# Block 0 of a metaformer layer: VectorE takes a row maximum and one low half ahead of the second piece of a difference of V's quadrants

## The chip, the cores and the metric

The kernel runs on the eight cores of one Trainium2 chip. Each core computes two of the sixteen batches and talks to no other core. The time is device microseconds of the slowest core, so a change counts only as far as it moves the core that ends last. One more execution was recorded by the hardware profiler; it has a time of its own and a record of every instruction on each core.

Engines: TensorE (PE, matrix products), VectorE (DVE), ScalarE (ACT), GpSimd (POOL), and SyncE (SP), which issues the transfers here.

## The reference

The part that matters here is the spatial attention of the convolution. For a batch b, with the layer's input after a temporal attention in `x_tat`:

```python
prod_s = einsum('bnt,btm->bnm', lhs_s, rhs_s)
S = einsum('nm,bmv->bnv', Vs, sigmoid(prod_s + bs))      # 1024 x 1024 by 1024 x 1024
S = softmax(S, axis=1)
rhs_c = einsum('kij,bij,bift->kbjft', cheb, S, x_tat)    # three masks cheb, K = 3
out = relu(einsum('kbjft,kfo->bjot', rhs_c, Theta))
```

The result is added to x; a layer norm over the tokens, a dense layer and a small mixture of low-rank experts follow. All of it is fp32 in the reference. The kernel splits each operand of its large products into a high and a low fp16 half and adds three products (high by high, high by low, low by high).

## The kernel before, in words

The 1024 rows of the product with `Vs` are worked in eight blocks of 128 columns of S (q = 0 to 7), each for two batches; a block and a batch are a unit. In blocks 1 to 7 the product is done by a Strassen-like scheme of seven half-size products instead of eight. This scheme needs four combinations of V's four quadrants (B11, B12, B21, B22, each in two pieces, h = 0 and 1), and these are made once, while block 0 runs with the eight plain products. The stretch of block 0 is the place of this change. What runs there at once:

- TensorE (line 1640) makes the sixteen tiles of y, the masked operand: y(0) to y(15), of 12 matmuls each. Between them it runs the plain products (line 1716, `plain_product(0)` to `(7)`, 12 matmuls each) and small products for the next block's sigmoid (line 1658). Tile y(n) waits until the low half of tile n - 2 has been made, since it takes its bank.
- ScalarE writes the high half of each tile (`y_high(n)`, line 1276), and the high half of each new combination of V (`v_high(8)` to `(15)`, line 1249). `v_high(8 + m)` waits for the (m + 1)-th piece of a combination.
- VectorE writes the low half of each tile (`y_low(n)`, line 765), makes the eight pieces of combinations (`v_combine(i, h)`, lines 656 and 658), adds bs for block 1 (`add_bs`, line 775), takes row maxima of the logits (`row_max`, line 939) and maxima of cheb (`ch_max`, line 885).
- GpSimd makes the low halves of the new combinations (`v_low_sum(8)` to `(15)`, line 466), in order. Each reads two operands from SBUF, and waits for its `v_high`.

`v_combine(i, h)` in lines 656 and 658 has two SBUF operands too, of 128 x 1024 fp32. `y_low`, `add_bs` and `row_max` read one of their operands, or their only one, from PSUM.

The order on each engine is written out by hand; there is no scheduler. A `link` makes VectorE wait for the end of the instruction before it goes on. `row_max(0, BA, 0)` waits for the second plain product; its value is used in the shift of the first softmax, well after this place (line 970). The names in the groups of rows: POOL line 466 is `v_low_sum`, DVE line 658 is `v_combine(0, 1)`, `(1, 0)`, ... as far as `(2, 1)`, and line 765 is `y_low`.

Of the kernel before, what the change touches and what calls it, by code (L numbers as in the profile page):

```python
# [49 lines left out]
def metaformer_program(nc, a, out):  # L50
    f32, f16, i32, u32 = mybir.dt.float32, mybir.dt.float16, mybir.dt.int32, mybir.dt.uint32
    ALU, ACT, AX = mybir.AluOpType, mybir.ActivationFunctionType, mybir.AxisListType

    def wait(eng, sem, value):

        if value > 0:
            eng.wait_ge(sem, value)

    root = ExitStack()
    with root:  # L60
# [208 lines left out]
        def y_bank(n):  # L269

            return bank[:, 0:2] if n < Y_EARLY and n % 2 == 0 else p_c if n % 2 else p_d
# [49 lines left out]
        B11, B12, B21, B22 = range(4)  # L321
# [41 lines left out]
        with nc.Block() as block:  # L363
# [250 lines left out]
            def _(dve):  # L614
                links = {}

                def link(ins, name="chain"):

                    links[name] = links.get(name, 0) + 1
                    ins.then_inc(s[name], 1)  # L620
                    dve.wait_ge(s[name], links[name])
# [28 lines left out]
                def v_combine(i, h, dst, other, op, fresh):  # L650

                    wait(dve, s["vc"], 2 * i + h)
                    dve.wait_ge(s["vs"], (1 + h, 3 + h, 3 + h, 3 + h)[i])
                    to, by = vstage[:, dst, 2 * h:2 * h + 2], vstage[:, other, 2 * h:2 * h + 2]
                    if fresh:
                        done = nc.vector.scalar_tensor_tensor(to, to, vsc[:, 0:1], by, ALU.mult, op)  # L656
                    else:
                        done = nc.vector.tensor_tensor(to, by if op == ALU.add else to, to if op == ALU.add else by, op)  # L658
                    done.then_inc(s["vc"], 1)
# [102 lines left out]
                def y_low(n):  # L762
                    b, t = n // NT, n % NT
                    dve.wait_ge(s["yh"], n + 1)
                    nc.vector.scalar_tensor_tensor(yx[:, b, t, 1].rearrange("p (h c) -> p h c", h=2), y_bank(n)[:, :, 0:KC // 2],  # L765
                                                   Y_UP / (X_UP * K_UP), yx[:, b, t, 0].rearrange("p (h c) -> p h c", h=2),
                                                   ALU.mult, ALU.subtract).then_inc(s["yl"], 1)
# [114 lines left out]
                def ch_max(q, k):  # L882
                    dve.wait_ge(s_ch[k], 16 * q + 16)
                    wait(dve, s["chsum"], q)
                    nc.vector.tensor_reduce(chm[:, k:k + 1], ch_of(q, k), AX.XY, ALU.max, apply_absolute_value=True).then_inc(s["chmax"], 1)  # L885
# [51 lines left out]
                def row_max(i, bank_, at):  # L937

                    link(nc.vector.tensor_reduce(mx[:, at:at + 1], p_l[:, bank_], AX.X, ALU.max))  # L939
# [13 lines left out]
                add_bs(1, 0, 0)  # L953
                y_low(7)
                ch_max(0, 2)
                v_combine(1, 1, B12, B11, ALU.subtract, False)
                y_low(8)
                dve.wait_ge(s["mm"], 2)
                row_max(0, BA, 0)
                v_combine(2, 0, B11, B22, ALU.add, False)  # L960
                y_low(9)
                add_bs(1, 0, 1)
# [244 lines left out]
            def _(act):  # L1207
# [44 lines left out]
                def v_scaled(i, src):  # L1252

                    act.wait_ge(s["vl"], 2 * [b for _, b in V_SPLIT].index(src) + 2)
                    for h in range(2):
                        tile = vstage[:, src, 2 * h:2 * h + 2]
                        nc.scalar.activation(tile, tile, ACT.Copy, scale=vsc[:, 0:1]).then_inc(s["vs"], 1)
# [762 lines left out]
```

## Time and profile before

| | |
|---|---|
| median of 3 runs | 392.24 us (390.77 to 392.64) |
| the profiled execution's own time | 391.47 us |
| its span, slowest core (core 3) | 389.7 us |
| spans of the eight cores | 386.4 to 389.7 us |
| PE busy | 371.4 us (95%) |
| DVE busy | 333.1 us (85%) |
| ACT busy | 228.6 us (59%) |
| POOL busy | 212.0 us (54%) |

The busy shares are averages over the whole program. The stretch of this change lies between 57 and 90 us, and there the shares are others. The page's line of forty slices (9.74 us each) shows it: in the seventh and eighth slices DVE is at 9 tenths, PE falls to 7 tenths in the seventh, and the granted TensorE clock falls to 8 tenths in the eighth.

```profile
PE   8999897999999999999999999999999999889995
DVE  2789999989898898989989889997989996986832
POOL 3003317883915912950790492099959996797100
PEclk9999999899999999999999999999999999999999
```

### The profile page before, as it was taken

The numbers are of one execution on the slowest core, as the hardware profiler recorded it, in microseconds if no ns is written. First come the engines' busy times: TensorE is split into PE (matmuls) and PEld (weight loads), VectorE is DVE, ScalarE is ACT, GpSimd is POOL, SyncE is SP. The second block draws the span as 40 slices with busy tenths as digits, with TensorE's granted clock in tenths as the row PEclk, the third lists the DMA queues.
The fourth block names the chain that finished last, engine by engine and source line by source line (L and its number), as shares of the span: only waits on it lengthen the run. The fifth ranks groups of instructions, "written<-read, shape, count | busy, mean of one in ns | idle before, by whom it ended". The sixth has DMA issues, their size and how long they took to land.

```text
span 389.7 us, 7950 instructions; the slowest of 8 cores (386.4 to 389.7 us)
## 1 busy us (share of the span) xinstructions
PE 371.4 (95%) x3078; PEld 267.8 (69%) x3078; DVE 333.1 (85%) x581; ACT 228.6 (59%) x321; POOL 212.0 (54%) x169
## 2 busy tenths in 40 slices
PE   8999897999999999999999999999999999889995
PEld 6666554556648846855874884686488457879995
DVE  2789999989898898989989889997989996986832
ACT  3699997576618536742761863575185569765500
POOL 3003317883915912950790492099959996797100
PEclk9999999899999999999999999999999999999999
DMA  8960103005311161081144106013230494000102
GB/s 202 325 206 21 54 2 108 2 4 159 108 56 56 64 209 53 3 209 62 56 117 154 56 22 181 13 42 98 65 110 2 113 311 135 3 3 2 63 22 82
DMA packets 11068, 34.57 MB, mean 89 GB/s; under 512 B 1086, under 2 KB 3774, under 8 KB 10518
## 3 DMA queue, kind: packets, MB, share of 16 engines
q1 hardware_dynamic: 11030, 34.05, 28.9%
q8 instruction: 25, 0.41, 0.4%
q14 instruction: 13, 0.11, 0.1%
HBM read 32.28 MB, written 1.57 MB: 87 GB/s over the span
## 4 chain that ended last, share of the span: by engine, by line
PE 55%; DVE 17%; issue 6%; ACT 2%; POOL 1%; DVEq 0%; ACTq 0%; POOLq 0%
PE bank L1698 24%; PE bank L1736 17%; PE bank L1915 8%; DVE main_arena L830 4%; PE bank L1725 3%; DVE main_arena L826 2%; DVE ch_max L885 2%; PE bank L1658 1%; DVE main_arena L658 1%; DVE yx_arena L765 1%; DVE main_arena L775 1%; DVE main_arena L656 1%; DVE mx L939 1%; POOL main_arena L485 1%; ACT main_arena L1369 1%
## 5 line engine op out<-in xcount | busy, mean ns | idle before, releaser
L1698 PE MATMUL bank<-vt_arena,main_arena 128*128 128x512 f16 x588 | 132.1, 379 | 0.0
L474 POOL TENSOR_TENSOR main_arena<-main_arena 128x512 f16<-128x512 f32 x53 | 68.7, 1319 | 96.5 <-ACT main_arena L1333 79.2
L1736 PE MATMUL bank<-yx_arena,main_arena 128*128 128x192 f16 x1152 | 99.8, 246 | 2.7 <-DVE main_arena L830 1.3
L1736 PEld LDWEIGHTS bank<-yx_arena,main_arena 128*128 128x128 f16 x1152 | 95.4, 98 | 5.6 <-DVE main_arena L830 2.4
L1698 PEld LDWEIGHTS bank<-vt_arena,main_arena 128*128 128x128 f16 x588 | 56.7, 98 | 62.0
L830 DVE TENSOR_TENSOR main_arena<-main_arena 128x1024 f16<-128x1024 f32 x47 | 69.6, 1483 | 3.6 <-ACT main_arena L1369 3.6
L826 DVE SCALAR_TENSOR_TENSOR main_arena<-ch_arena,ch_scale,bank 128x1024 f32<-128x1024 f32 x46 | 57.4, 1278 | 13.2 <-PE bank L1725 11.5
L1369 ACT ACTIVATE main_arena<-main_arena 128x1024 f16<-128x1024 f32 x48 | 50.4, 1053 | 26.4 <-DVE main_arena L826 25.4
L1317 ACT ACTIVATE main_arena<-main_arena 128x1024 f32<-128x1024 f32 x15 | 15.7, 1049 | 42.1 <-DVE main_arena L775 42.0
L1333 ACT ACTIVATE main_arena<-main_arena 128x512 f16<-128x512 f32 x51 | 29.5, 619 | 14.1 <-POOL main_arena L488 12.8
L1915 PE MATMUL bank<-vt_arena 128*128 128x192 f16 x384 | 33.3, 246 | 1.6 <-DVE vt_arena L354 1.3
L1915 PEld LDWEIGHTS bank<-vt_arena 128*128 128x128 f16 x384 | 31.5, 98 | 2.2 <-issue 2.2
L1640 PE MATMUL bank<-yx_arena,ch_arena 96*128 96x288 f16 x192 | 25.9, 288 | 3.8 <-DVE yx_arena L765 3.4
L885 DVE TENSOR_REDUCE ch_max<-ch_arena 128x1 f32<-128x1024 f32 x23 | 27.8, 1208 | 0.3 <-DMA ch_arena<-in_cheb 0.3
L1640 PEld LDWEIGHTS bank<-yx_arena,ch_arena 96*128 96x128 f16 x192 | 18.2, 98 | 10.0 <-DVE yx_arena L765 3.9
L1716 PE MATMUL bank<-vt_arena,main_arena 128*128 128x512 f16 x96 | 23.4, 396 | 1.3 <-issue 0.7
L775 DVE SCALAR_TENSOR_TENSOR main_arena<-bank,fac,main_arena 128x512 f32<-128x512 f32 x32 | 23.6, 741 | 0.0
L466 POOL TENSOR_TENSOR vt_arena<-main_arena,vt_arena 128x1024 f16<-128x1024 f32 x8 | 20.5, 2577 | 5.4 <-ACT vt_arena L1249 5.4
L359 POOL TENSOR_TENSOR yx_arena<-main_arena,ch_arena 96x576 f32<-96x576 f32 x2 | 3.2, 1617 | 29.8 <-DVE main_arena L759 29.8
L1552 PE MATMUL bank<-ones_over_n 128*128 128x256 f16 x135 | 18.4, 293 | 1.1 <-POOL amax L449 1.0
L1716 PEld LDWEIGHTS bank<-vt_arena,main_arena 128*128 128x128 f16 x96 | 9.7, 103 | 12.8 <-issue 3.9
L1376 ACT ACTIVATE row_arena<-bank,nmx,fac 128x1024 f32<-128x1024 f32 x9 | 10.9, 1206 | 12.7 <-DVE nmx L872 12.7
(296 smaller groups left out, 562.9 us busy)
## 6 DMA issues: line engine op xcount, KB each, us to landing
ch_arena<-in_cheb SPq DMA_DIRECT2D x23, 512.0 KB, 4.9
main_arena<-in_vst SPq DMA_DIRECT2D x4, 1024.0 KB, 16.0
main_arena<-in_bs SPq DMA_DIRECT2D x8, 512.0 KB, 4.0
ch_arena<-in_wt SPq DMA_DIRECT2D x8, 512.0 KB, 4.8
main_arena<-in_wt SPq DMA_DIRECT2D x4, 1024.0 KB, 10.2
out<-ch_arena SPq DMA_DIRECT2D x8, 192.0 KB, 2.5
x<-in_x SPq DMA_DIRECT2D x2, 384.0 KB, 5.3
x<-in_x SPq DMA_DIRECT2D x1, 768.0 KB, 8.2
```

The source lines that it names most:

```text
L474: nc.gpsimd.tensor_tensor(sig[q % 2][:, SIG_AT[f], 1], src, sig[q % 2][:, SIG_AT[f], 0], ALU.subtract).then_inc(s["lo"], 1)
L775: nc.vector.scalar_tensor_tensor(z[:, i, h], src, fac[:, 0:1], bst[:, 4 * h:4 * h + 4, :].rearrange("p t v -> p (t v)"), ALU.mult, ALU.add ...
L826: nc.vector.scalar_tensor_tensor(pk[:, k % 2], ch_of(n // 2, k), chs[:, (n // 2) % 2, 0:1], p_ct, ALU.mult, ALU.mult).then_inc(s["pk"], 1)
L830: nc.vector.tensor_tensor(pkx[:, 1, k], pk[:, k % 2], pkx[:, 0, k], ALU.subtract).then_inc(s["pkl"], 1)
L885: nc.vector.tensor_reduce(chm[:, k:k + 1], ch_of(q, k), AX.XY, ALU.max, apply_absolute_value=True).then_inc(s["chmax"], 1)
L1333: nc.scalar.activation(sig[q % 2][:, SIG_AT[f], 0], src, ACT.Copy).then_inc(s["hi"], 1)
L1369: nc.scalar.activation(pkx[:, 0, k], pk[:, k % 2], ACT.Copy).then_inc(s["pkh"], 1)
L1640: last = nc.tensor.matmul(y_bank(n)[:, c, 0:KC // 2], xt[:, b, w, half, t * P:(t + 1) * P], kx[b][:, m, half, c * (KC // 2):(c + 1) * (KC ...
L1698: last = nc.tensor.matmul(p_l[:, b], sig[q % 2][:, SIG_AT[f], w, t * P:(t + 1) * P], vt[:, v, x, t], start=(start and t == 0 and w == 0 an ...
L1716: last = nc.tensor.matmul(p_l[:, b], sig[0][:, SIG_AT[f], w, t * P:(t + 1) * P], vt[:, v, x, t], start=(start and t == 0 and w == 0 and x ...
L1736: last = nc.tensor.matmul(p_d[:, i, 0:C], pkx[:, w, k, t], yx[:, i, t, m, k * C:(k + 1) * C], start=(t == 0 and k == 0 and w == 0 and m == 0),
L1915: nc.tensor.matmul(o_bank(j)[:, i], wx(2 * j + i)[:, w, c], zx[:, m, c, b * C:(b + 1) * C], start=(c == 0 and i == 0 and w == 0 and m == 0 ...
```

## The change

In block 0, VectorE's list held the second piece of B12 - B11 (`v_combine(1, 1)`), then the low half of y(8), then the wait for the second plain product and the row maximum. Now the wait and the row maximum come first, then the low half of y(8), then the piece.

```diff
                 add_bs(1, 0, 0)
                 y_low(7)
                 ch_max(0, 2)
-                v_combine(1, 1, B12, B11, ALU.subtract, False)
-                y_low(8)
                 dve.wait_ge(s["mm"], 2)
                 row_max(0, BA, 0)
+                y_low(8)
+                v_combine(1, 1, B12, B11, ALU.subtract, False)
                 v_combine(2, 0, B11, B22, ALU.add, False)
                 y_low(9)
                 add_bs(1, 0, 1)
```

VectorE's instructions in block 0, from `y_low(7)` to `add_bs(1, 0, 1)`. Line 658 is a piece of a combination, line 765 a low half of y, line 939 the row maximum, line 885 the maximum of a cheb mask:

```order
 L765 SCALAR_TENSOR_TENSOR yx_arena<-bank,yx_arena 128x576
 L885 TENSOR_REDUCE ch_max<-row_arena 128x1
-L658 TENSOR_TENSOR main_arena<-main_arena 128x1024
-L765 SCALAR_TENSOR_TENSOR yx_arena<-bank,yx_arena 128x576
 L939 TENSOR_REDUCE mx<-bank 128x1
-L658 TENSOR_TENSOR main_arena<-main_arena 128x1024
+L765 SCALAR_TENSOR_TENSOR yx_arena<-bank,yx_arena 128x576
+L658 TENSOR_TENSOR main_arena<-main_arena 128x1024 x2
 L765 SCALAR_TENSOR_TENSOR yx_arena<-bank,yx_arena 128x576
 L775 SCALAR_TENSOR_TENSOR main_arena<-bank,fac,main_arena 128x512
```

The two pieces of line 658, which had a low half and the row maximum between them, now stand one behind the other. No instruction is added or taken away, and the orders of the four other queues are the same.

## Rows read from the trace of the kernel before

**Rows 1.** Spans and mean granted clock of three of the cores.

```profile
core 0: 389.2 us, clock 1.000
...
core 2: 388.6 us, clock 1.000
core 3: 389.7 us, clock 0.996
```

**Rows 2.** Busy time by stretch, core 3: us, PE, PEld, DVE, ACT, POOL, clock, DMA.

```profile
57.00:85.00 28.00, 24.56 (x163) 15.32 (x161) 27.77 (x28) 19.65 (x25) 22.64 (x10) 0.94 0.12 38
70.00:72.00 2.00, 2.00 (x7) 0.85 (x6) 2.00 (x3) 1.34 (x2) 2.00 (x1) 0.50 0.00 0
```

**Rows 3.** Timeline of DVE, core 3: start, duration, what (count), idle before it.

```profile
64.73 3.17 DVE L658 TENSOR_TENSOR main_arena<-main_arena 128x1024 f32<-128x1024 f32 x1
67.83 0.74 DVE L765 SCALAR_TENSOR_TENSOR yx_arena<-bank,yx_arena 128x576 f16<-128x576 f32 x1
68.49 0.68 DVE L939 TENSOR_REDUCE mx<-bank 128x1 f32<-128x512 f32 x1
69.20 1.77 DVE L658 TENSOR_TENSOR main_arena<-main_arena 128x1024 f32<-128x1024 f32 x1
70.89 0.74 DVE L765 SCALAR_TENSOR_TENSOR yx_arena<-bank,yx_arena 128x576 f16<-128x576 f32 x1
```

**Rows 4.** Timeline of POOL in the same stretch, core 3.

```profile
64.70 2.12 POOL L466 TENSOR_TENSOR vt_arena<-main_arena,vt_arena 128x1024 f16<-128x1024 f32 x1
...
66.78 3.11 POOL L466 TENSOR_TENSOR vt_arena<-main_arena,vt_arena 128x1024 f16<-128x1024 f32 x1
```

**Rows 5.** Timeline of DVE in the same part of the program, core 0.

```profile
65.43 1.21 DVE L658 TENSOR_TENSOR main_arena<-main_arena 128x1024 f32<-128x1024 f32 x1
...
67.95 1.76 DVE L658 TENSOR_TENSOR main_arena<-main_arena 128x1024 f32<-128x1024 f32 x1
69.63 0.74 DVE L765 SCALAR_TENSOR_TENSOR yx_arena<-bank,yx_arena 128x576 f16<-128x576 f32 x1
```

**Rows 6.** Timeline of POOL there, core 0.

```profile
65.41 3.22 POOL L466 TENSOR_TENSOR vt_arena<-main_arena,vt_arena 128x1024 f16<-128x1024 f32 x1
```

**Rows 7.** Timeline of DVE, core 7: `v_combine(1, 1)`.

```profile
64.79 1.22 DVE L658 TENSOR_TENSOR main_arena<-main_arena 128x1024 f32<-128x1024 f32 x1
```

**Rows 8.** Timeline of DVE, core 3, earlier: the second of two `v_low` in a row.

```profile
46.51 2.18 DVE L647 SCALAR_TENSOR_TENSOR vt_arena<-main_arena,v_scale,vt_arena 128x1024 f16<-128x1024 f32 x1
```

**Rows 9.** Timeline of POOL beside it, core 3.

```profile
45.81 1.80 POOL L474 TENSOR_TENSOR main_arena<-main_arena 128x512 f16<-128x512 f32 x1 [3.30 <-ACT main_arena L1342]
```

**Rows 10.** Timeline of DVE, core 2: `y_low(9)` and `y_low(13)`.

```profile
71.25 0.74 DVE L765 SCALAR_TENSOR_TENSOR yx_arena<-bank,yx_arena 128x576 f16<-128x576 f32 x1
...
82.93 0.74 DVE L765 SCALAR_TENSOR_TENSOR yx_arena<-bank,yx_arena 128x576 f16<-128x576 f32 x1
```

**Rows 11.** Timeline of DVE, core 3: `v_combine(3, 1)` and `y_low(13)`.

```profile
78.72 2.22 DVE L656 SCALAR_TENSOR_TENSOR main_arena<-main_arena,v_scale 128x1024 f32<-128x1024 f32 x1
...
83.31 0.74 DVE L765 SCALAR_TENSOR_TENSOR yx_arena<-bank,yx_arena 128x576 f16<-128x576 f32 x1
```

**Rows 12.** Timeline of DVE, core 0: `y_low(13)`.

```profile
81.31 0.74 DVE L765 SCALAR_TENSOR_TENSOR yx_arena<-bank,yx_arena 128x576 f16<-128x576 f32 x1
```

**Rows 13.** Timeline of PE, core 3: y(10), `plain_product(4)`, and y(15).

```profile
68.63 1.99 PE L1640 MATMUL bank<-yx_arena,ch_arena 96*128 96x288 f16 x12 [2.80 <-DVE yx_arena L765]
70.41 4.13 PE L1716 MATMUL bank<-vt_arena,main_arena 128*128 128x512 f16 x12
...
84.11 1.64 PE L1640 MATMUL bank<-yx_arena,ch_arena 96*128 96x288 f16 x12 [0.64 <-DVE yx_arena L765]
```

**Rows 14.** Timeline of PE, core 2: y(10) and `plain_product(4)`.

```profile
68.98 1.65 PE L1640 MATMUL bank<-yx_arena,ch_arena 96*128 96x288 f16 x12 [2.80 <-DVE yx_arena L765]
70.47 2.76 PE L1716 MATMUL bank<-vt_arena,main_arena 128*128 128x512 f16 x12
```

**Rows 15.** Timeline of ACT, core 3: the second softmax of block 0.

```profile
95.02 1.21 ACT L1376 ACTIVATE row_arena<-bank,nmx,fac 128x1024 f32<-128x1024 f32 x1 [1.20 <-DVE nmx L872]
```

## The prediction

> **What bounds the kernel now.** I read the spans first, then busy time by stretch, then the timelines of VectorE and GpSimd at the place of the change, on more than one core, and last TensorE's. The spans say which core counts: core 3, with 389.7 us, closely followed by core 0 with 389.2 [rows 1]. Core 3's span leaves 391.47 - 389.7 = 1.8 us outside it in the profiled execution. The profiled time is 0.8 us below the median of the runs, 392.24, and inside their range.
>
> The program as a whole is bound by TensorE, but this stretch is not. From 57 to 85 us VectorE is busy for 27.77 of 28 us, TensorE for 24.56 [rows 2]. The reader should see that TensorE's two gaps here both end on a low half of y: 2.80 us before y(10) and 0.64 us before y(15) [rows 13]. So VectorE's list sets the time up to y(15), and what is worth something here is what makes that list shorter. The list loses no instruction. It can change only by how long its instructions take.
>
> They don't take the same time. `v_combine(1, 1)` takes 3.17 us on core 3 [rows 3] and 1.21 on core 0 [rows 5]. Core 2 is like core 3; cores 1 and 4 to 7 are like core 0 (six in all, from core 0 to core 7) [rows 5, 7]. The timeline of GpSimd tells why. On core 3 its `v_low_sum(9)` is issued at 64.70, 30 ns ahead of the piece at 64.73; it takes 2.12 us, to 66.82, and the piece ends at 67.90 [rows 3, 4]. On core 0 it is issued at 65.41, 20 ns ahead of the piece at 65.43, and there it is the one that takes longer: 3.22 us [rows 5, 6]. So one of the two waits until the other has ended, and in this race the start is so close that it falls either way. (The Trainium skill, "SBUF — State Buffer", section "Who interferes with whom", states that a VectorE instruction with two SBUF inputs and a GpSimd instruction that reads SBUF exclude each other for a whole instruction; by that rule, the trace agrees.)
>
> **The change part by part.** The row maximum and the low half read PSUM and are not held up: 0.68 and 0.74 us beside a running `v_low_sum` [rows 3, 4]. They move ahead at no price of their own. The row maximum keeps its wait for the second plain product, long past by then, and its link; together they take 69.20 - 68.49 = 0.71 us. The low half takes 68.49 - 67.83 = 0.66 us to the next issue [rows 3].
>
> *Core 0 (and five like it).* The row maximum is issued where the piece was, at 65.43. The piece follows at 65.43 + 0.71 + 0.66 = 66.80. `v_low_sum(9)` now starts at 65.41 without a rival and runs its 2.12 us, to 67.53 [rows 4, 6]. The race is lost for certain. The piece ends 1.08 us after GpSimd does (67.90 - 66.82 on core 3), at 68.61. Next comes `v_combine(2, 0)`, which used to stand two instructions later. `v_low_sum(10)` has been waiting since 67.53 and goes first: I take this from core 3's earlier pair of `v_low`, where the GpSimd instruction that waited from 45.81 ended at 47.61, while the second `v_low`, issued at 46.51, ended only at 48.69, again 1.08 us after it [rows 8, 9]. A `v_low_sum` that waited ends 1.99 us after VectorE's end (66.78 + 3.11 - 67.90) [rows 3, 4], so at 70.60; `v_combine(2, 0)` ends at 70.60 + 1.08 = 71.68, and `y_low(9)` is issued 0.08 us before that, at 71.60. Before it stood at 69.63 [rows 5]. Loss: 1.97 us.
>
> Behind it nothing is made up. VectorE has no idle time to fill, and `y_low(9)` to `y_low(13)` takes 81.31 - 69.63 = 11.68 us on core 0 [rows 5, 12] and 82.93 - 71.25 = 11.68 on core 2, which had the long wait [rows 10]. On the path behind `y_low(13)` stand y(15), its halves and the second softmax of block 0, whose start is 95.02 - 83.31 = 11.71 us later on core 3 [rows 11, 15]. From there TensorE is nearly without gaps, so I let the loss go through whole: core 0 ends at 389.2 + 2.0 = 391.2.
>
> *Core 2.* The piece had the long wait already. It is issued 1.37 us later, still under the same `v_low_sum(9)`, and ends at the same time. The gap between the two pieces, 1.37 us, was spent beside `v_low_sum(10)`, and now the second piece spends it waiting for the same `v_low_sum`. No change: 388.6.
>
> *Core 3.* By the same working `y_low(9)` stays at 70.89 (the piece waits from 66.10 to 66.82 and ends at 67.90; the next waits until 69.89). But core 3 has another cost. After TensorE's gap of 2.80 us the granted clock fell to half, 1.2 GHz: 0.50 from 70 to 72 us [rows 2], y(10) took 1.99 us and `plain_product(4)` 4.13 [rows 13], where core 2 at 2.4 GHz after the same gap shows 1.65 and 2.76 [rows 14]. That made later `v_high`s and so a later `v_low_sum` late, `v_combine(3, 1)` took 2.22 us [rows 11], and from `y_low(9)` to `y_low(13)` core 3 needed 83.31 - 70.89 = 12.42 us instead of 11.68. With the new order `y_low(8)` ends 2.4 us earlier there, TensorE's gap shrinks to about 0.4 us, and I count the fall of the clock as gone: -0.74 us, 389.0.
>
> TensorE's early y(10) itself brings nothing: it then waits for `y_low(9)` before y(11) and for `y_low(10)` before y(12), gaps of about 1.2 and 1.9 us on core 0, in place of one of 0.83.
>
> The slowest core is then core 0: 391.2 + 1.8 = 393.0 us, and I say 392.9, since a core whose race was lost before may be the one that ends last. The unknown is the length of the waits. From below: if each instruction ran as the free one, no loss, 0. From above: the piece waits whole, 3.17 - 1.21 = 1.96 us, and the next 1.77 instead of a free 1.21, 0.56 more: 2.5 us. I take 1.97, near the rows of the same instructions.
>
> The Trainium skill ("SBUF — State Buffer", section "A bandwidth-pool intuition that's wrong") has the blocked side start some 115 ns after the other's end. By that each blocked piece would end 0.12 + 1.21 = 1.33 us after GpSimd instead of the row's 1.08, and the new chain of two pieces and one `v_low_sum` would put `y_low(9)` at 72.35, an estimate from that page; core 0's loss would be 2.7 us and the time 393.7. The row decides, since it is of this very pair.
>
> **The rivals.** *VectorE keeps the port.* If the next piece, queued directly behind, gets in before the waiting `v_low_sum(10)`, it ends at 68.61 + 1.13 = 69.74, and `y_low(9)` stands at 69.66, as before on core 0. Cores 2 and 3 become like the six and gain 2. Core 0 ends last, at 389.2: 391.0 us. For it: the two stand in a row. Against it: rows 8 and 9, where the waiting GpSimd instruction went first.
>
> *The clock falls elsewhere (slower).* The gaps of 1.2 and 1.9 us before y(11) and y(12) are new on six cores. If the granted clock drops there to half, y(12) costs 0.34 and `plain_product(5)` 1.37 us more (1.99 against 1.65, 4.13 against 2.76) [rows 13, 14], together 1.7. y(13) would end at about 83.8 instead of 82.1 on core 0; its high half, and so `y_low(13)`, would come at 84.6 instead of 83.3. It decides from the point at which y(13) ends later than 82.6. That adds 1.2 us: 394.2. For it: core 3. Against it: core 2 had a gap of 2.80 and kept its clock, and these are shorter.
>
> *TensorE's gap is the cost.* If it were on the path, taking 2.4 us from it on core 3 would give 391.47 - 2.4 = 389.1. Against it: y(15) waits for VectorE at its end all the same.
>
> **How the numbers follow.** The main case, all cores in the long pattern: 0.70; VectorE keeps the port: 0.13; the clock: 0.11; TensorE's gap: 0.03; others 0.03. In the main case the slowest core may be one that gains nothing, near 391.5, or core 0 with the upper bound, 393.5. The range takes in the first two rivals: 391.0 to 394.3. A measurement of this kernel tells no change from about 0.5% (1.96 us) on. The main case is 0.7 us above the median, so it is "same" unless the runs of before that lie low (390.77) are typical, which I give 0.13 in all; with half of the clock's case slower is 0.19. Faster is the last rival and a part of the first: 0.06. Same: 0.75.
>
> **What would show it.** On all eight cores the two pieces in a row take about 1.8 and 3.1 us, and `y_low(9)` is issued 6.2 us after the row maximum begins. The cores' starts of the second softmax lie within 1 us of each other (now 2.7). TensorE's gap before y(10) is under 1 us, those before y(11) and y(12) are over 1, and core 3's clock stays whole. A second piece of under 1.3 us on core 0 would prove me wrong, and so would a `y_low(13)` less than 1.5 us later there.

## The result and the profile after

The changed kernel takes 393.36 us (median of 22 runs), the kernel before, measured beside it, 391.24 us. The ratio is 1.0048, with a 95% interval of 1.0033 to 1.0062: slower, by about half a percent. (A few disturbed executions of either kernel are left out of every ratio here.)

The profiled execution took 394.26 us. These are the spans of its cores, with the mean granted clock of TensorE; they answer to [rows 1]:

```profile
core 0: 392.5 us, clock 0.993
core 1: 388.6 us, clock 0.999
core 2: 391.4 us, clock 0.995
core 3: 389.3 us, clock 1.000
core 4: 390.3 us, clock 0.996
core 5: 390.5 us, clock 0.996
core 6: 391.0 us, clock 0.994
core 7: 389.0 us, clock 1.000
```

There are two groups: cores 1, 3 and 7 end at 388.6 to 389.3 with a clock of 0.999 or more, the five others at 390.3 to 392.5 with 0.996 or less. Before, core 3 alone had so little.

**The port.** VectorE's timeline of the changed kernel on core 0 (start, duration, line, what); it answers to [rows 3, 5]:

```profile
64.57 0.68 DVE L939 TENSOR_REDUCE mx<-bank 128x1 f32<-128x512 f32 x1
65.28 0.76 DVE L765 SCALAR_TENSOR_TENSOR yx_arena<-bank,yx_arena 128x576 f16<-128x576 f32 x1
65.96 1.79 DVE L658 TENSOR_TENSOR main_arena<-main_arena 128x1024 f32<-128x1024 f32 x1
67.78 3.04 DVE L658 TENSOR_TENSOR main_arena<-main_arena 128x1024 f32<-128x1024 f32 x1
70.74 0.74 DVE L765 SCALAR_TENSOR_TENSOR yx_arena<-bank,yx_arena 128x576 f16<-128x576 f32 x1
```

And GpSimd's beside it, `v_low_sum(9)` and `(10)`, answering to [rows 4, 6]:

```profile
64.54 2.13 POOL L466 TENSOR_TENSOR vt_arena<-main_arena,vt_arena 128x1024 f16<-128x1024 f32 x1
...
66.62 3.12 POOL L466 TENSOR_TENSOR vt_arena<-main_arena,vt_arena 128x1024 f16<-128x1024 f32 x1
```

The reader is to see the chain: `v_low_sum(9)` runs freely to 66.67; the piece issued at 65.96 ends 1.08 us after it, at 67.75; `v_low_sum(10)`, which was waiting, ends 1.99 us after that, at 69.74; the second piece, issued at 67.78, ends at 70.82. `y_low(9)` is issued 6.17 us after the row maximum. The other seven cores show the same (pieces of 1.79 to 1.83 and 3.03 to 3.04 us), so the race that six cores used to win is now lost on all eight.

**The clock.** TensorE's timeline on core 0, from y(10) to `plain_product(5)`, answering to [rows 13, 14]:

```profile
66.10 1.64 PE L1640 MATMUL bank<-yx_arena,ch_arena 96*128 96x288 f16 x12 [0.43 <-DVE yx_arena L765]
67.58 2.75 PE L1716 MATMUL bank<-vt_arena,main_arena 128*128 128x512 f16 x12
71.55 1.64 PE L1640 MATMUL bank<-yx_arena,ch_arena 96*128 96x288 f16 x12 [1.21 <-DVE yx_arena L765]
...
75.35 1.76 PE L1640 MATMUL bank<-yx_arena,ch_arena 96*128 96x288 f16 x12 [1.94 <-DVE yx_arena L765]
76.91 4.36 PE L1716 MATMUL bank<-vt_arena,main_arena 128*128 128x512 f16 x12
```

The same two groups on core 3:

```profile
76.31 1.64 PE L1640 MATMUL bank<-yx_arena,ch_arena 96*128 96x288 f16 x12 [1.93 <-DVE yx_arena L765]
77.79 2.75 PE L1716 MATMUL bank<-vt_arena,main_arena 128*128 128x512 f16 x12
```

The gap before y(10) has shrunk to 0.43 us, and two gaps of 1.21 and 1.94 us stand behind it. On core 0 `plain_product(5)` then takes 4.36 us, on core 3 after the same gap 2.75. The stretches tell why: from 76 to 80 us the granted clock is 0.59 of full speed on core 0 (part of it at half, 1.2 GHz) and 1.00 (2.4 GHz) on core 3. First core 0, then core 3 (columns as in [rows 2]):

```profile
76.00:80.00 4.00, 4.00 (x17) 1.80 (x15) 3.96 (x7) 2.85 (x4) 4.00 (x2) 0.59 0.00 0
```

```profile
76.00:80.00 4.00, 3.69 (x23) 2.22 (x24) 3.96 (x7) 2.90 (x5) 4.00 (x3) 1.00 0.00 0
```

What it costs is seen at `y_low(13)`. On core 0 VectorE, which never waited here before, waits for the high half of y(13):

```profile
83.69 0.76 DVE L765 SCALAR_TENSOR_TENSOR yx_arena<-bank,yx_arena 128x576 f16<-128x576 f32 x1 [1.20 <-ACT yx_arena L1276]
```

From `y_low(9)` to `y_low(13)` it takes 83.69 - 70.74 = 12.95 us there, and 11.67 on core 3. Cores 2, 4, 5 and 6 are like core 0 (12.93 to 12.95), cores 1 and 7 like core 3. That is 1.28 us for a fall of the clock. Both costs reach the second softmax. Its start on core 0, after and then before:

```profile
95.40 1.21 ACT L1376 ACTIVATE row_arena<-bank,nmx,fac 128x1024 f32<-128x1024 f32 x1 [1.20 <-DVE nmx L872]
```

```profile
93.02 1.21 ACT L1376 ACTIVATE row_arena<-bank,nmx,fac 128x1024 f32<-128x1024 f32 x1 [1.20 <-DVE nmx L872]
```

The two executions did not reach this stretch at the same moment, so the start is best counted from `y_low(7)`, the last low half ahead of the change, at 62.78 us after and 63.64 before. It is 32.62 us against 29.38, 3.24 us later: 1.97 of the port and 1.27 of the clock (12.95 - 11.68).

### The profile page after: what moved, and what is told of

It is laid out like the page before. It is cut to its first block, busy times and chain, and to the rows that moved or that the text cites. A ratio compares the mean times of both kernels' runs of the same rounds, so it can differ in the third digit from the quotient of the medians.

```text
span 392.5 us, 7951 instructions; the slowest of 8 cores (388.6 to 392.5 us)
## 1 busy us (share of the span) xinstructions
PE 372.4 (95%) x3078; PEld 267.5 (68%) x3078; DVE 331.9 (85%) x581; ACT 228.8 (58%) x321; POOL 213.2 (54%) x169
## 4 chain that ended last, share of the span: by engine, by line
PE 55%; DVE 21%; ACT 10%; issue 9%; DMA 2%; POOL 2%; DVEq 0%; ACTq 0%; POOLq 0%
PE bank L1698 19%; PE bank L1736 17%; PE bank L1915 8%; DVE main_arena L830 4%; DVE main_arena L826 3%; PE bank L1725 3%; DVE ch_max L885 2%; ACT vt_arena L1249 2%; DMA ch_arena<-in_cheb 2%; DVE main_arena L775 2%; PE bank L1552 1%; PE bank L1658 1%; ACT yx_arena L1234 1%; PE bank L1716 1%; DVE main_arena L658 1%
## 5 line engine op out<-in xcount | busy, mean ns | idle before, releaser
L466 POOL TENSOR_TENSOR vt_arena<-main_arena,vt_arena 128x1024 f16<-128x1024 f32 x8 | 21.7, 2745 | 5.2 <-ACT vt_arena L1249 5.2
```

## The experiments

Two theories were to be told apart. *The port*: a piece of a combination that is issued while a `v_low_sum` runs waits for its end, so every later issue costs up to 2 us. *The clock*: the longer gaps of TensorE make its clock fall on more cores, each for 1.3 us. Each kernel was timed beside the kernel before. The last three columns are taken over the runs that count for the ratio, from the span and the mean granted clock of each core: the mean of all cores' spans, the mean span of the run's slowest core, and the share of cores whose mean clock over the whole program was 0.997 or less. In the profiled executions every core at 0.996 or less had its fall in block 0; the only one at 0.997 had it in the last 2 us of its span.

| kernel | ratio to before (95%) | mean span | slowest | clock fell |
|---|---|---|---|---|
| before (as measured beside the first four) | 1 | 387.5 | 389.7 | 16% |
| changed | 1.0048 (1.0033 to 1.0062) | 389.9 | 391.4 | 63% |
| row maximum alone ahead | 1.0037 (1.0019 to 1.0055) | 389.6 | 391.0 | 75% |
| low half alone ahead | 1.0039 (1.0015 to 1.0063) | 389.9 | 391.4 | 65% |
| changed, GpSimd waits for the piece | 0.9965 (0.994 to 0.999) | 386.8 | 388.3 | 1% |
| changed, zeros in two gaps | 0.9996 (0.9979 to 1.0013) | 388.9 | 390.0 | 0% |
| before, GpSimd waits for the piece | 0.9974 (0.9959 to 0.9989) | 387.7 | 389.1 | 1% |
| order with ch_max later | 0.9971 (0.9954 to 0.9989) | 387.5 | 388.7 | 3% |
| before, zeros in the gap | 0.9961 (0.9939 to 0.9983) | 387.2 | 388.8 | 0% |
| changed, GpSimd waits for both pieces | 0.9966 (0.9943 to 0.999) | 387.2 | 388.6 | 0% |
| changed, zeros in one gap | 0.9996 (0.9973 to 1.002) | 388.6 | 389.6 | 0% |

The kernel before was run again with each batch: 387.5 to 387.8, 389.7 to 389.9, and 13 to 17%.

**One part alone: the row maximum ahead.**

```diff
+                dve.wait_ge(s["mm"], 2)
+                row_max(0, BA, 0)
                 v_combine(1, 1, B12, B11, ALU.subtract, False)
                 y_low(8)
-                dve.wait_ge(s["mm"], 2)
-                row_max(0, BA, 0)
                 v_combine(2, 0, B11, B22, ALU.add, False)
```

> One part of the change alone: only the row maximum goes ahead of v_combine(1, 1); y_low(8) stays behind it. Port theory (a piece issued while v_low_sum(9) runs waits for its end): the piece is issued 0.71 us later than before, so it loses on all eight cores and takes about 2.5 us; v_combine(2, 0) then takes 1.8 to 2.5; y_low(9) is issued 6.1 to 6.2 us after the row maximum begins, as in the changed kernel; ratio to before 1.003 to 1.006. Rival (what costs is that the two pieces stand one behind the other): with y_low(8) between them the loss is gone on the six cores that used to win, ratio 1.000. TensorE's gap before y(10) is 2.8 us on all cores, so the clock may fall there instead.

VectorE on core 0 of this kernel:

```profile
65.41 2.47 DVE L658 TENSOR_TENSOR main_arena<-main_arena 128x1024 f32<-128x1024 f32 x1
67.81 0.74 DVE L765 SCALAR_TENSOR_TENSOR yx_arena<-bank,yx_arena 128x576 f16<-128x576 f32 x1
68.47 2.48 DVE L658 TENSOR_TENSOR main_arena<-main_arena 128x1024 f32<-128x1024 f32 x1
70.87 0.74 DVE L765 SCALAR_TENSOR_TENSOR yx_arena<-bank,yx_arena 128x576 f16<-128x576 f32 x1
```

The two waits are shared out differently, 2.47 and 2.48 us, but `y_low(9)` is as late as in the changed kernel (6.17 us after the row maximum began at 64.70). So it isn't the standing one behind the other that costs: it is that the first piece comes later. TensorE's gap was as expected, 2.81 us before y(10), and the clock fell behind it:

```profile
68.61 1.72 PE L1640 MATMUL bank<-yx_arena,ch_arena 96*128 96x288 f16 x12 [2.81 <-DVE yx_arena L765]
70.12 4.40 PE L1716 MATMUL bank<-vt_arena,main_arena 128*128 128x512 f16 x12
```

From `y_low(9)` to `y_low(13)` this core needs 83.30 - 70.87 = 12.43 us, so a fall in this place costs 12.43 - 11.67 = 0.76 us, about as on core 3 of the kernel before (0.74), and not the 1.28 that it costs one product later. That may be why this order is not slower than the changed one although the clock fell on more cores (75% against 63%).

**The other part alone: the low half ahead.**

```diff
+                y_low(8)
                 v_combine(1, 1, B12, B11, ALU.subtract, False)
-                y_low(8)
                 dve.wait_ge(s["mm"], 2)
                 row_max(0, BA, 0)
```

> The other part alone: only y_low(8) goes ahead of v_combine(1, 1); the row maximum stays between the two pieces. Port theory: the piece is issued 0.66 us later and loses on all cores, y_low(9) is as late as in the changed kernel; y(10) is early, TensorE's gaps before y(11) and y(12) are about 1.2 and 1.9 us as there, so the granted clock falls on about as many cores: ratio 1.003 to 1.006. Rival (pieces one behind the other): ratio 1.000.

The pieces take 2.52 and 2.44 us on core 0, `y_low(9)` follows at 71.19, and the ratio is that of the changed kernel within its interval. The clock fell on 65% of the cores, though the gap before y(11) was 1.81 us and not the 1.2 that I expected; on cores 1 and 7 of the profiled execution it fell behind that gap already and stayed low for 7 us, twice as long as on core 0 of the changed kernel. Either part alone does the whole harm, and the two do not add: once the piece is issued inside `v_low_sum(9)`, its exact place no longer matters.

**Take the collision away.** In the changed kernel, GpSimd starts `v_low_sum(9)` only when the first piece is done:

```diff
                 for j in range(2 * PLAIN, 2 * len(V_SPLIT)):
+                    if j == 2 * PLAIN + 1:
+                        pool.wait_ge(s["vc"], 4)
                     v_low_sum(j)
```

> The changed kernel, in which GpSimd waits for v_combine(1, 1) before it starts v_low_sum(9), so the two cannot meet. Port theory: the piece takes 1.2 us on all cores, v_combine(2, 0) 1.2 to 1.3, y_low(9) is issued 3.6 to 3.8 us after the row maximum begins instead of 6.2, and the ratio to before is 0.993 to 1.000. Rival (the loss is TensorE's, from the clock that falls in the gaps before y(11) and y(12)): these gaps change little and the ratio stays at 1.004 to 1.005. Rival (GpSimd's chain is the bound, and its late start comes back in the last pieces): v_combine(2, 1) to (3, 1) wait longer, y_low(13) is no earlier than in the changed kernel, ratio 1.003 or more.

VectorE, core 0 (the lines of this kernel are two further down):

```profile
66.36 1.22 DVE L660 TENSOR_TENSOR main_arena<-main_arena 128x1024 f32<-128x1024 f32 x1
...
67.61 1.23 DVE L660 TENSOR_TENSOR main_arena<-main_arena 128x1024 f32<-128x1024 f32 x1
68.75 0.75 DVE L767 SCALAR_TENSOR_TENSOR yx_arena<-bank,yx_arena 128x576 f16<-128x576 f32 x1
```

GpSimd, core 0:

```profile
67.65 3.18 POOL L466 TENSOR_TENSOR vt_arena<-main_arena,vt_arena 128x1024 f16<-128x1024 f32 x1 [2.67 <-DVE main_arena L660]
```

A wait added on the engine that nobody is short of makes both pieces free. `y_low(9)` comes 3.78 us after the row maximum (64.97) instead of 6.17, TensorE's gaps shrink to 0.42 and 0.93 us, and the clock stays whole. The ratio went from 1.0048 to 0.9965. The second piece wins a close start here: `v_low_sum(9)` is issued 40 ns behind it. This run doesn't split the two causes, as it removes both. It shows that GpSimd's later start doesn't come back later: `y_low(9)` to `y_low(13)` is 11.68 us, as before.

**Take only the fall of the clock away.** The changed kernel with matmuls that add zeros to the bank of the running product, in the two gaps. The zeros stand in a tile that is filled with its own values only much later.

```diff
+                nc.gpsimd.memset(id16[:, :], 0.0).then_inc(s["memset"], 1)
...
+                def add_zeros(count):
+                    pe.wait_ge(s["memset"], 8)
+                    for _ in range(count):
+                        nc.tensor.matmul(p_l[:, BB, 0:2 * P], id16[:, :], ones16, start=False, stop=False, skip_group_check=True)
...
                 plain_product(4)
+                add_zeros(10)
                 y(11)
                 prod(1, 1, 0)
+                add_zeros(16)
                 y(12)
```

> The changed kernel with 10 and 16 matmuls of 256 columns, which add zeros to the bank of the running product, in TensorE's gaps before y(11) and y(12). Clock theory (the half clock of plain_product(5) on part of the cores is a cost of its own, about 1.1 us on each): the granted clock stays whole in block 0 on all cores, y_low(13) comes 11.7 us after y_low(9) everywhere, y_low(9) itself is as late as in the changed kernel, and the ratio to before falls from 1.0048 to 1.001 to 1.003. Port theory alone: the clock doesn't matter for the slowest core, ratio stays at 1.005.

TensorE, core 0 (line 1559 in this kernel's count is the zeros):

```profile
71.17 1.25 PE L1559 MATMUL bank<-ones_over_n,ident 128*128 128x256 f16 x10
72.55 1.65 PE L1647 MATMUL bank<-yx_arena,ch_arena 96*128 96x288 f16 x12
...
74.25 1.91 PE L1559 MATMUL bank<-ones_over_n,ident 128*128 128x256 f16 x16
76.35 1.64 PE L1647 MATMUL bank<-yx_arena,ch_arena 96*128 96x288 f16 x12 [0.19 <-DVE yx_arena L766]
77.83 2.75 PE L1723 MATMUL bank<-vt_arena,main_arena 128*128 128x512 f16 x12
```

`plain_product(5)` takes 2.75 us, and the clock fell on none of 88 cores. VectorE's pieces are as long as in the changed kernel (1.80 and 3.04 us on core 0), and `y_low(13)` follows `y_low(9)` by 11.67 to 11.68 us on all cores. The ratio is 0.9996: by its middle more was won back than the 1.001 to 1.003 that I expected, though the interval reaches to 1.0013. The port is the only cost left in this kernel. It shows in the mean span of all cores, 388.9 against 387.5, and seems to show hardly in the slowest, 390.0 against 389.7. But the 389.7 has falls of the clock in it that this kernel hasn't; the price of the port needs a kernel before whose clock is whole too, and that is the run with zeros further down.

**Which gap?** The same with the filling before y(12) alone.

> The changed kernel with the 16 matmuls of zeros in the gap before y(12) alone, and none before y(11). If the clock falls by the longer gap (1.93 us before y(12)), it is whole here as with both fillings, ratio 0.999 to 1.002. If both gaps together make it fall, some of the cores still fall, and the ratio lies between 1.001 and 1.005.

The clock fell on no core here either, ratio 0.9996. The gap of 1.2 us alone is harmless here; it takes the one of 1.9 us. Whether that one would do it without the gap of 1.2 us ahead of it was not run.

**Decide the race in the kernel before.** The wait of the third experiment, put into the kernel before.

> The kernel before, in which GpSimd waits for v_combine(1, 1) before it starts v_low_sum(9): the race is decided for VectorE on every core, and nothing else is changed. Port theory: the piece takes 1.2 us on all eight cores, y_low(7) to y_low(9) takes 6.0 us or less everywhere, TensorE's gap before y(10) is 0.8 us and the granted clock falls on no core; the slowest core gains what its lost race cost, ratio to before 0.995 to 0.998. Rival (the race doesn't decide which core is last): ratio 1.000.

The first piece takes 1.21 to 1.22 us on all eight cores, and the ratio is 0.9974. The race of [rows 3, 5], with the falls of the clock that stand behind a lost one, cost the kernel before a quarter of a percent. The second piece takes 1.99 us here, as `v_low_sum(9)` now ends 0.2 us later than on a core that wins by itself; the expectation of 6.0 us or less from `y_low(7)` to `y_low(9)` missed by that (6.22).

**Decide it by VectorE's order.** No wait is added; the maximum of cheb goes behind `y_low(8)`.

```diff
                 y_low(7)
-                ch_max(0, 2)
-                v_combine(1, 1, B12, B11, ALU.subtract, False)
-                y_low(8)
                 dve.wait_ge(s["mm"], 2)
                 row_max(0, BA, 0)
+                v_combine(1, 1, B12, B11, ALU.subtract, False)
+                y_low(8)
+                ch_max(0, 2)
                 v_combine(2, 0, B11, B22, ALU.add, False)
```

> An order of VectorE's alone, with no new wait: row maximum, v_combine(1, 1), y_low(8), then ch_max(0, 2), then v_combine(2, 0). The piece is issued about 0.4 us earlier than in the kernel before, while v_low_sum(8) still runs. Port theory: it waits for that one's end and then goes ahead of v_low_sum(9), about 1.5 us in all, on every core; y_low(9) comes as early as on the six cores that won before; ratio 0.995 to 0.998. Rival (a piece that waits doesn't go first when two GpSimd instructions stand one behind the other): it takes about 3.6 us on all cores, ratio 1.004.

VectorE and then GpSimd, core 0:

```profile
65.10 1.53 DVE L658 TENSOR_TENSOR main_arena<-main_arena 128x1024 f32<-128x1024 f32 x1
...
68.34 1.35 DVE L658 TENSOR_TENSOR main_arena<-main_arena 128x1024 f32<-128x1024 f32 x1
69.62 0.74 DVE L765 SCALAR_TENSOR_TENSOR yx_arena<-bank,yx_arena 128x576 f16<-128x576 f32 x1
```

```profile
63.40 2.14 POOL L466 TENSOR_TENSOR vt_arena<-main_arena,vt_arena 128x1024 f16<-128x1024 f32 x1 [2.61 <-ACT vt_arena L1249]
...
65.49 3.12 POOL L466 TENSOR_TENSOR vt_arena<-main_arena,vt_arena 128x1024 f16<-128x1024 f32 x1
```

The piece is issued at 65.10, inside `v_low_sum(8)`, which ends at 65.54; it ends at 66.63, and `v_low_sum(9)`, issued at 65.49, is the one that waits. On all eight cores the piece that waited (1.50 to 1.53 us) went ahead of the next instruction of the engine that had just ended, as `v_low_sum(10)` does in the changed kernel. `y_low(9)` stands 5.90 us behind `y_low(7)`, and the ratio is 0.9971.

**The clock in the kernel before.** 14 matmuls of zeros ahead of y(10), into the bank that the next plain product overwrites.

> The kernel before, with 14 matmuls of 256 columns of zeros in TensorE's gap before y(10), into a bank that the next plain product overwrites. Clock theory: the clock falls in block 0 only on cores that lost the race and so had a gap of 2.8 us; with the gap partly filled it falls on none, such cores gain 0.7 us, and the others lose nothing: ratio 0.998 to 1.000. The race itself is untouched, some cores still show the 3.17 us piece. Rival (the fall costs as much here as in the changed kernel, 1.3 us or more on the slowest core): 0.996 or less.

Three of the eight profiled cores lost the race (3.18 us for the piece). On core 0, one of them, the gap is down to 1.28 us and the product behind it takes 2.75 us:

```profile
65.54 1.69 PE L1559 MATMUL bank<-ones_over_n,ident 128*128 128x256 f16 x14
68.51 1.64 PE L1647 MATMUL bank<-yx_arena,ch_arena 96*128 96x288 f16 x12 [1.28 <-DVE yx_arena L766]
69.99 2.75 PE L1723 MATMUL bank<-vt_arena,main_arena 128*128 128x512 f16 x12
```

The ratio is 0.9961, below the 0.998 to 1.000 that I expected, with an interval (up to 0.9983) that reaches it at its edge only. The rival that I had set at 0.996 or less is as near. A fall costs [rows 11] 0.74 us on the path from `y_low(9)` to `y_low(13)` in block 0, and the slowest core gained more, 388.8 against 389.9 in this batch. The spans of the kernel before explain a part. In 55 of its 80 runs beside the experiments the core that ended last was one whose clock had fallen, though only 15% of all cores had; in the 20 runs in which no clock fell the slowest core ended at 388.9. So a fall on a single core was often enough to set the time. Taking 0.74 us off each fallen core of this batch would still leave 389.4 on the average; the other 0.6 us stay open.

This run gives the measure for the port. Both orders with a whole clock: the slowest core ends at 388.8 us in the order before, and at 390.0 and 389.6 in the changed one, ratios 0.9961 against 0.9996 twice. The port alone costs the slowest core about 1 us. (Within the changed order, GpSimd's wait against the zeros gives more, 388.3 against 390.0, but that takes away also what the lost races cost the kernel before.)

**Both pieces out of the way.** The changed kernel, with GpSimd waiting for the second piece too (5 in place of 4).

> The changed kernel, in which GpSimd waits for v_combine(2, 0), the second of the two pieces, before it starts v_low_sum(9): there is no close start left in this place. Port theory: both pieces take 1.2 us on all cores, y_low(9) comes 5.6 us after y_low(7), no core's clock falls in block 0, and the ratio to before is 0.995 to 0.998, like the run with the wait for the first piece. Rival (GpSimd's later start comes back at the end of its eight low sums, behind which the first mask waits): 0.998 or more.

The pieces take 1.22 and 1.23 us, and the ratio is 0.9966, no different from the wait for one piece; `v_combine(2, 1)` takes 2.05 us in place of 1.83, so 0.2 us comes back.

Five kernels beat both the one before and the changed one. In none of them did the clock fall on more than about 3% of the cores. Their ratios, 0.9961 to 0.9974, can't be told apart by their intervals. The changed order with GpSimd's wait has the lowest median, 389.74 us.

## Why the prediction was right, and where not

The predicted time, 392.9 us, is 0.5 us from the measured median, and the range holds it; the ratio lies at the upper edge of "same". But two of its terms were wrong, in opposite directions.

- *VectorE's list bounds the stretch, and nothing is made up behind it.* Borne out: `y_low(9)` to `y_low(13)` took 11.67 us on the three cores with a whole clock, and the low half as late as expected came through to the softmax.
- *The two waits of the pieces on each core.* Borne out, within 0.1 us: 1.79 and 3.04 us on core 0 against about 1.8 and 3.1, and 6.17 us from the row maximum to `y_low(9)`, the figure of the working. The cores that had lost before lose nothing new (7.96 to 8.01 us from `y_low(7)` on all eight).
- *The waiting GpSimd instruction goes first.* Borne out; the rival in which VectorE keeps the port fell on all cores.
- *The blocked piece ends 1.08 us after the other.* Borne out, as 67.75 - 66.67 shows. The Trainium skill ("SBUF — State Buffer", section "A bandwidth-pool intuition that's wrong") has a blocked side go on some 115 ns after the other's end, measured there on GpSimd blocked by VectorE. The estimate from it, 1.33 us, is not what these rows show for a blocked VectorE.
- *"I count the fall of the clock as gone."* This is the step that failed. The gap before y(10) did shrink, to 0.43 us. But the fall did not go, it moved and spread: it came behind the gap before y(12), on five of eight profiled cores and 63% in all runs, where it had been on 16%. I had this as a rival with its right place and price (1.2 us against 1.28 measured, by the late high half of y(13)), and gave it 0.11, because core 2 had kept its clock after a gap of 2.80 us. One core that kept it was no measure of how often it falls: behind a gap of 2.81 us it fell on 75% of the cores with the row maximum alone ahead. On core 0 of the profiled execution the rival came out as written, 391.2 + 1.2 = 392.4 us against 392.5.
- *"The slowest core is then core 0."* This term was mis-sized. A core that used to win the race does lose the 1.97 us, but I took the order of the cores in one execution, with such a core close to the end, for the usual one. In 55 of 80 runs of the kernel before the slowest core was one with a fallen clock, so most likely one that had lost the race already, as the fall stands behind the gap that a lost race makes. With the clock whole in both orders, the port costs the mean core 1.5 to 1.7 us (387.2 against 388.9 and 388.6) and the slowest core 0.8 to 1.2 (388.8 against 390.0 and 389.6), where I let 2.0 go through (389.2 to 391.2).
- *The clock on the slowest core.* I counted 0.5 us for it in the kernel before (389.7 - 389.2) and nothing in the changed one. By the same runs it is 1.1 in the kernel before (389.9 - 388.8) and 1.4 to 1.8 in the changed one (391.4 against 390.0 and 389.6), so the clock adds 0.3 to 0.7 where I had it take 0.5 away.
- *"The cores' starts of the second softmax lie within 1 us of each other."* They lie 1.26 us apart, from 94.61 to 95.87 us.

So the errors offset each other: 2.0 - 0.5 = 1.5 us were predicted for the slowest core, and about 1 us for the port and half a microsecond for the clock were found. That the sum came out near is partly luck. These parts are differences of means, each with an uncertainty of 0.1 to 0.3 us, and the gain from the zeros in the kernel before isn't explained in full; that the port is worth more than the clock in the difference between the two kernels is likely, not certain. The chances were too low for the clock.

## What to carry to other kernels

Where VectorE and GpSimd both read two operands from SBUF, the place of an instruction in time is worth more than its place in the order: read from the trace which one is issued first, on every core, and if the starts are within some tens of nanoseconds, decide the race by a wait on the engine that has time to spare. A gap of TensorE that goes from one place comes back at the next thing that it waits for, so count the new gaps on all cores before a fall of the clock is written off. For a kernel whose time is that of its slowest core, ask which core that is over many runs: here the loss of 2 us on the cores that were ahead cost the slowest one about 1, and a fall of the clock on one core in seven marked the core that set the time in two runs of three. And a cost is priced by taking away the same thing on both sides: the changed kernel with a whole clock must be set against the kernel before with a whole clock.

## What was not expected of the hardware

- The race is decided within a few nanoseconds, and the record that starts first need not win [rows 3 to 6]. On the sixteen profiled cores of the kernel before and of the same with zeros, GpSimd's record started 27 to 35 ns ahead on the five where it won; on the eleven where VectorE won, it started anywhere from 11 ns behind to 27 ns ahead.
- Behind gaps of 1.2 and 1.9 us, with some 2 us of matmuls between them, the granted clock fell to half on about two cores in three; behind one gap of 2.8 us, on about three in four. With the gap of 1.9 us filled by matmuls of zeros it fell on none of 88 cores.
